# A six-layer shifted-token transformer on eight cores: the same operations issued in another order on four engines

**Profiler page.** How to read it: one execution, slowest core, us unless ns; L and a number is a source line. 1 busy time by engine, 2 the same in 40 slices (tenths; PEclk the granted TensorE clock), 3 DMA queues, 4 the chain that set the end, 5 groups by cost and what they waited for, 6 DMA issues and landing times.

```text
span 271.2 us, 7671 instructions; the slowest of 8 cores (270.1 to 271.2 us)
## 1 busy us (share of the span) xinstructions
PE 253.7 (94%) x2646; PEld 176.7 (65%) x2646; DVE 231.4 (85%) x585; ACT 192.5 (71%) x354; POOL 162.9 (60%) x182
## 2 busy tenths in 40 slices
PE   8979899998999999999999999999999999998785
PEld 8735676576676577576667667567567567566564
DVE  5798988998998998998998998998998998897624
ACT  6758578588588588588578578678678677678532
POOL 6779393586386387387387377378378377457000
PEclk9999999999999999999999999999999999999999
DMA  6944625805624714723824634823733712303200
GB/s 151 281 147 109 163 84 127 193 17 126 148 80 98 191 49 112 172 69 86 180 73 99 162 92 93 167 75 79 174 101 82 201 56 69 89 4 74 66 10 12
DMA packets 18039, 29.58 MB, mean 109 GB/s; under 512 B 3024, under 2 KB 5328, under 8 KB 18000
## 3 DMA queue, kind: packets, MB, share of 16 engines
q1 hardware_dynamic: 17712, 28.95, 43.1%
q10 hardware_dynamic: 288, 0.13, 0.2%
HBM read 17.14 MB, written 0.13 MB: 64 GB/s over the span
## 4 chain that ended last, share of the span: by engine, by line
PE 58%; DVE 12%; issue 6%; ACT 5%; POOL 3%; ACTq 0%; DVEq 0%; POOLq 0%
PE proj L1324 21%; PE turn L1310 12%; PE mix L1403 8%; PE ffn L1425 7%; PE score L1371 4%; PE score L1358 2%; ACT gate L636 2%; DVE gate L951 2%; POOL rcos L436 1%; DVE hT L977 1%; POOL qkr L443 1%; DVE root L816 1%; DVE peak L879 1%; PE stats L1434 1%; ACT L630 1%
## 5 line engine op out<-in xcount | busy, mean ns | idle before, releaser
L1324 PE MATMUL proj<-wqkv,x_attn 128*128 128x512 f32 x144 | 76.7, 617 | 2.0 <-ACT sq L560 0.5
L436 POOL TENSOR_TENSOR rcos<-rcos,rsin 128x512 f32<-128x512 f32 x24 | 30.5, 1272 | 27.6 <-DVE rsin L857 21.3
L452 POOL TENSOR_TENSOR rsin<-q_raw,tables 128x512 f32<-128x512 f32 x24 | 30.5, 1271 | 22.3 <-ACT q_raw L567 22.3
L459 POOL TENSOR_TENSOR rcos<-rcos,rsin 128x512 f32<-128x512 f32 x24 | 30.5, 1272 | 14.3 <-DVE root_h L820 11.3
L560 ACT ACTIVATE sq<-proj 128x512 f32<-128x512 f32 x48 | 28.2, 599 | 11.4 <-PE proj L1324 6.8
L848 DVE TENSOR_TENSOR rcos<-proj,tables 128x512 f32<-128x512 f32 x48 | 33.0, 688 | 3.6 <-ACT sq L560 2.1
L1310 PE MATMUL turn<-ident,qkr 128*128 128x128 f32 x192 | 30.1, 280 | 2.1 <-POOL qkr L443 0.9
L834 DVE TENSOR_REDUCE ssum<-sq 128x16 f32<-128x1024 f32 x24 | 29.2, 1217 | 3.0 <-ACT sq L560 2.7
L466 POOL TENSOR_TENSOR qkr<-rcos,rnorm 128x512 f32<-128x512 f32 x24 | 25.0, 1043 | 10.5 <-issue 8.4
L1403 PEld LDWEIGHTS mix<-v,pT 128*32 128x32 f32 x768 | 19.8, 109 | 17.5 <-ACT pT L610 10.3
L443 POOL TENSOR_TENSOR qkr<-rcos,rnorm 128x512 f32<-128x512 f32 x24 | 25.0, 1042 | 10.1 <-issue 7.4
(11 more groups left out here) (118 smaller groups left out, 482.9 us busy)
## 6 DMA issues: line engine op xcount, KB each, us to landing
wqkv<-in_Wqkv_dram SPq DMA_DIRECT2D x36, 256.0 KB, 5.2
v<-vn SPq DMA_DIRECT2D x72, 128.0 KB, 2.4
wo<-in_Wo_dram SPq DMA_DIRECT2D x12, 256.0 KB, 5.2
v<-vn SPq DMA_DIRECT2D x36, 64.0 KB, 2.0
w<-in_W_dram SPq DMA_DIRECT2D x6, 342.0 KB, 5.7
w<-in_W_dram SPq DMA_DIRECT2D x6, 192.0 KB, 6.0
rotary<-in_rotary_dram SPq DMA_DIRECT2D x2, 160.0 KB, 6.5
rotary<-in_rotary_dram SPq DMA_DIRECT2D x2, 128.0 KB, 4.8
```

The costliest lines, as they stand in the source:

```text
L436: nc.gpsimd.tensor_tensor(rcos[:, h, K], rcos[:, h, K], rsin[:, h, K], ALU.add).then_inc(k_added[h], 1)
L452: nc.gpsimd.tensor_tensor(halves(rsin[:, h, Q]), halves(q_raw[:, h])[:, :, ::-1, :], rotary_table(u, Q, 1), ALU.mult).then_inc(q_rotated_s ...
L459: nc.gpsimd.tensor_tensor(rcos[:, h, Q], rcos[:, h, Q], rsin[:, h, Q], ALU.add).then_inc(q_added[h], 1)
L1324: nc.tensor.matmul(proj_bank[h if i == V else i][:, :], x_attn[:, tokens(u)], wqkv[:, layer(u) % 2, h, i], start=True, stop=True).then_inc ...
```

**Starting point.**

| | us |
|---|---|
| median of 3 runs (lowest, highest) | 274.61 (273.79, 274.83) |
| the profiled execution | 273.13 |
| its span, slowest core | 271.2 |
| TensorE busy | 253.7 (94%) |
| VectorE busy | 231.4 (85%) |
| ScalarE busy | 192.5 (71%) |
| GpSimd busy | 162.9 (60%) |

**Reference program.**

```python
for i in range(6):
    # attention: x @ Wqkv, l2norm, scales, rotary tables, windowed softmax, @ Wo
    x = attn_layer(shift_tokens(x), Wqkv[i], q_scale[i], k_scale[i], Wo[i]) + x
    # feed-forward: layer norm, W1 (value, gate), a * gelu(gate), W2
    x = ffn_layer(shift_tokens(x), ln_g[i], ln_b[i], W1[i], b1[i], W2[i], b2[i]) + x
...
x = x + first_attention(xn) + stack(xn)
```

**Change tried.** The calls on TensorE, VectorE, ScalarE and GpSimd stand in another order, in the first units, in the loop over the middle ones and in the last units; the loops now also cover units that had lists of their own. In thirteen functions the waits stand in another order. Every operation, buffer and bank is the same, and so is their number. In the TensorE list the unread matmuls of the end are issued behind the last `narrow` instead of between the steps of the last feed-forward block. Cut to the middle loops, the end on TensorE and examples of the waits:

```diff
@@ -431,14 +431,14 @@
 
             def add_keys(u, h):
                 if live(u):
+                    pool.wait_ge(k_rotated_sin[h], u + 1)
                     pool.wait_ge(rotated_cos[K][h], u + 1)
-                    pool.wait_ge(k_rotated_sin[h], u + 1)
                     nc.gpsimd.tensor_tensor(rcos[:, h, K], rcos[:, h, K], rsin[:, h, K], ALU.add).then_inc(k_added[h], 1)
...
@@ -484,65 +484,41 @@
                 for part in (*COSINES, *SINES):
                     table(0, i, part)
...
-            for s in range(3, 11):
-                rotate_queries(s - 1, 0)
-                add_queries(s - 1, 0)
-                norm_keys(s - 1, 0)
-                rotate_queries(s - 1, 1)
+
+            for s in range(1, 11):
                 add_queries(s - 1, 1)
-                norm_queries(s - 1, 0)
-                inverse_root(s - 2)
+                add_keys(s - 1, 1)
                 norm_queries(s - 1, 1)
-                add_keys(s - 1, 1)
                 norm_keys(s - 1, 1)
+                add_keys(s, 0)
                 layer_tables(s - 1)
-                add_keys(s, 0)
-
-            rotate_queries(10, 0)
-            add_queries(10, 0)
-            norm_keys(10, 0)
-            rotate_queries(10, 1)
+                rotate_queries(s, 0)
+                add_queries(s, 0)
+                norm_keys(s, 0)
+                rotate_queries(s, 1)
+                norm_queries(s, 0)
+                inverse_root(s - 1)
+
...
 
             def square(u, h, i):
                 if live(u):
+                    if i == K:
+                        act.wait_ge(k_rotated_sin[h], u + 1)
+                        act.wait_ge(rotated_cos[K][h], u + 1)
                     act.wait_ge(proj_done[i][h], u + 1)
                     wait_unit_before(act, summed[h], u)
-                    if i == K:
-                        act.wait_ge(rotated_cos[K][h], u + 1)
-                        act.wait_ge(k_rotated_sin[h], u + 1)
                     nc.scalar.activation(sq[:, h, i], proj_bank[i][:, :], ACT.Square).then_inc(squared[i][h], 1)
 
             def copy_queries(u, h):
...
-            for s in range(2, 10):
+
+            for s in range(2, 12):
+                numerators(s - 2, 1)
+                copy_queries(s - 1, 0)
+                probs_out(s - 2, 1)
+                mixed_out(s - 2, 0)
+                square(s - 1, 1, Q)
+                mixed_out(s - 2, 1)
+                copy_queries(s - 1, 1)
+                square(s - 1, 1, K)
+                load_table(s - 2, ACT.Gelu)
+                square_centred(s - 2)
+                value_out(s - 1, 0)
+                key_out(s - 1, 0)
+                value_out(s - 1, 1)
+                query_out(s - 1, 0)
+                gelu(s - 2, 0)
+                gelu(s - 2, 1)
+                gelu(s - 2, 2)
+                load_table(s - 2, ACT.Exp)
+                query_out(s - 1, 1)
                 numerators(s - 1, 0)
                 key_out(s - 1, 1)
                 probs_out(s - 1, 0)
                 square(s, 0, K)
                 square(s, 0, Q)
-                numerators(s - 1, 1)
-                copy_queries(s, 0)
-                probs_out(s - 1, 1)
-                mixed_out(s - 1, 0)
-                copy_queries(s, 1)
-                mixed_out(s - 1, 1)
-                square(s, 1, Q)
-                square(s, 1, K)
-                load_table(s - 1, ACT.Gelu)
-                square_centred(s - 1)
-                key_out(s, 0)
-                value_out(s, 1)
-                query_out(s, 0)
-                value_out(s, 0)
-                gelu(s - 1, 0)
-                gelu(s - 1, 1)
-                gelu(s - 1, 2)
-                query_out(s, 1)
-                load_table(s - 1, ACT.Exp)
-
...
                     wait_unit_before(dve, h_ready, u * NF)
                     nc.vector.tensor_tensor(gate[0:PART], by_part(stat_bank, 0), spread_scale(), ALU.mult).then_inc(gates_scaled, 1)
@@ -970,8 +898,8 @@
 
             def gated(u, f):
                 if live(u):
+                    dve.wait_ge(gate_ready, u * NF + f + 1)
                     dve.wait_ge(values_scaled, u + 1)
-                    dve.wait_ge(gate_ready, u * NF + f + 1)
                     dve.wait_ge(value_bias_ready, layer(u) + 1)
                     at = VALUES + f * (P + 1)
                     nc.vector.scalar_tensor_tensor(hT[0:PART, f], ffn_bank[0:PART, at:at + P], b1[0:PART, layer(u), 0, f:f + 1],
...
             add_folded(1, 1)
 
-            for s in range(3, 10):
+            for s in range(3, 11):
                 scale_gates(s - 2)
                 scale_values(s - 2)
                 add_folded(s - 2, 0)
@@ -1161,72 +1082,35 @@
                 below_peak(s - 1, 0)
                 add_ffn(s - 2)
                 denominators(s - 1, 0)
+                rotate_sin(s, 0)
                 rotate_cos(s, 0, K)
-                rotate_sin(s, 0)
-                reciprocals(s - 1, 0)
                 peaks(s - 1, 1)
                 below_peak(s - 1, 1)
+                reciprocals(s - 1, 0)
                 sum_squares(s, 0)
                 normalise(s - 1, 0)
+                inverse_norms(s, 0, (0,))
+                rotate_cos(s, 0, Q)
+                inverse_norms(s, 0, (1,))
                 denominators(s - 1, 1)
-                inverse_norms(s, 0, (0, 1))
+                inverse_norms(s, 0, (2,))
                 reciprocals(s - 1, 1)
-                inverse_norms(s, 0, (2,))
-                rotate_cos(s, 0, Q)
                 inverse_norms(s, 0, (3,))
                 normalise(s - 1, 1)
+                inverse_norms(s, 0, (4,))
+                rotate_sin(s, 1)
+                inverse_norms(s, 0, (5,))
                 rotate_cos(s, 1, K)
-                inverse_norms(s, 0, (4, 5, 6, 7))
-                rotate_sin(s, 1)
+                inverse_norms(s, 0, (6, 7))
                 rotate_cos(s, 1, Q)
                 add_attention(s - 1)
                 sum_squares(s, 1)
-                inverse_norms(s, 1, (0,))
                 scale_channels(s - 1)
                 variance_eps(s - 1)
-                inverse_norms(s, 1, (1, 2, 3, 4, 5))
+                inverse_norms(s, 1, (0, 1, 2, 3, 4, 5, 6, 7))
                 add_folded(s - 1, 1)
-                inverse_norms(s, 1, (6, 7))
                 spread_out(s - 1)
...
 
@@ -1363,8 +1239,11 @@
                 if not live(u):
                     return
                 t = u % TILES
+                if h == 1:
+                    pe.wait_ge(k2_ready[1], (u + 1) * 2)
                 pe.wait_ge(qT_ready[h], u + 1)
-                pe.wait_ge(k2_ready[h], (u + 1) * 2)
+                if h == 0:
+                    pe.wait_ge(k2_ready[0], (u + 1) * 2)
                 for p in range(PAIRS):
                     for w in range(TWIN):
...
-            for s in range(2, 10):
+
+            for s in range(2, 12):
+                mix(s - 2, 0)
+                turn_probs(s - 2, 1, (s - 2, 0, PROBS))
+                project(s - 1, 1, K, (s - 1, 0, K))
+                mix(s - 2, 1)
+                turn_mixed(s - 2, 0, (s - 2, 1, PROBS))
+                project(s - 1, 1, Q, (s - 1, 0, Q))
+                turn_mixed(s - 2, 1, (s - 2, 0, MIXED))
+                project_out(s - 2, 0)
+                project_out(s - 2, 1)
+                project(s - 1, 0, V, (s - 1, 1, K))
+                centre(s - 2)
+                mask(s - 1, 0)
+                turn_keys(s - 1, 0, (s - 2, 1, K))
+                variance(s - 2)
+                project(s - 1, 1, V, (s - 1, 1, Q))
+                widen_gates(s - 2)
+                spread_root(s - 2)
+                turn_queries(s - 1, 0, (s - 1, 0, K))
+                widen_values(s - 2)
+                score(s - 1, 0)
+                turn_queries(s - 1, 1, (s - 1, 0, Q))
+                narrow(s - 2, 0)
                 narrow(s - 2, 1)
                 narrow(s - 2, 2)
+                mask(s - 1, 1)
                 turn_keys(s - 1, 1, (s - 1, 1, Q))
-                mask(s - 1, 1)
+                turn_probs(s - 1, 0, (s - 2, 1, MIXED))
                 project(s, 0, K, (s - 1, 0, V))
-                turn_probs(s - 1, 0, (s - 2, 1, MIXED))
                 score(s - 1, 1)
                 project(s, 0, Q, (s - 1, 1, V))
-                mix(s - 1, 0)
-                mask(s, 0)
-                turn_probs(s - 1, 1, (s - 1, 0, PROBS))
-                project(s, 1, K, (s, 0, K))
-                mix(s - 1, 1)
-                turn_mixed(s - 1, 0, (s - 1, 1, PROBS))
-                project(s, 1, Q, (s, 0, Q))
-                turn_mixed(s - 1, 1, (s - 1, 0, MIXED))
-                project_out(s - 1, 0)
-                project_out(s - 1, 1)
-                project(s, 0, V, (s, 1, K))
-                turn_keys(s, 0, (s - 1, 1, K))
-                centre(s - 1)
-                project(s, 1, V, (s, 1, Q))
-                variance(s - 1)
-                widen_gates(s - 1)
-                turn_queries(s, 0, (s, 0, K))
```

(184 more changed lines are left out.)

190 lines of the change are left out of this document (23 added, 167 removed).

**Predicted.** TensorE was taken to bound the middle, busy 21.28 of 22 us. 274.6 - 1 (middle units) - 1 (last unit) = 272.6, rounded up to 272.9 us for the first units' doubt; 8 times in 10 between 269.5 and 276.5.

**Effect.** Slower: a run takes 12.9% more time than it did.

The kernel after takes 309.74 us (309.62 to 309.96), before 274.6 us (273.8 to 274.8): 1.129 times the time, 95% interval 1.126 to 1.132, or 35 us more. (A fourth run of before, 287.8 us, was disturbed and is left out.) All cores lose alike, 305.6 to 308.0 us of span.

What follows compares the result with a forecast made beforehand.

Steps and rivals of the forecast that it cites:

- The step that failed: Middle loop, second half of the queries: norm ends roughly 1 us later, transpose stands still some 0.6 us, mostly absorbed.
- It was to be hidden: Middle loop: most of the transpose's 0.6 us stall eats the last feed-forward matmul's 0.37 us wait, since that waits for VectorE.
- The new orders of TensorE and GpSimd: Middle loop: more work ahead of the probabilities' transpose, variance root earlier; net 0 to 0.25 us per unit, about 1 overall.
- The last unit: Key copy no longer behind the 1.28 us table load, 0.97 us of unread matmuls off the chain; about 1 us won.
- The first units: First units of the kernel: taken as even, within 1 us either way; forecast rounded up to 272.9 us for this doubt.
- The rival named for a slower kernel: Query transpose stall not absorbed, ten units pay 0.3 us each, nothing won at end: 277.6 us; slower by over 0.5%: 0.23.

**Why the prediction was wrong.**

The prediction was 272.9 us, with 269.5 to 276.5 as its range; the kernel takes 309.7.

**The main cause of the 35 us: small VectorE steps now start while GpSimd runs a 1.27 us operation, and wait for its end.** The inverse norm takes eight VectorE steps of 0.17 us. After the change GpSimd does two adds right behind the variance root, when VectorE does these steps for the second half of the heads; a step that starts inside an add is shown for 1.29 us, the next for 1.20, and both end within 0.03 us of the add. Over the kernel the eight groups of steps grow from 42 to 72 us of VectorE's time. With only GpSimd's two adds back in their old places the kernel took 289.7 us, 20 less; with only the adds moved, in the kernel before, that one took 294.3, 20 more. With no order changed, but GpSimd waiting until the steps are done, the steps fell to 0.18 and 0.17 us and the kernel took 291.5, 18 less. So it is the overlap, not the order or the operands of the steps. Of the 20 us, 12 are what TensorE's lower clock costs, which comes behind the waits that the overlap brings.

The Trainium skill, page "SBUF — State Buffer", section "Who interferes with whom", says that a VectorE instruction with two SBUF inputs contends with a GpSimd instruction that reads SBUF, through a port the two share; by its "Summary: rules for kernel authors" the one that comes second is blocked until the first is done. For operations on 128x512 the trace agrees: the slowed steps with two inputs read SBUF twice, while the 1.22 us sum of squares, a reduction, and the 0.69 us products out of PSUM keep their times beside GpSimd's adds. The steps with one tensor input (the floor and the first guess, 0.66 and 0.96 us when slowed) fit the remark of the same section of the Trainium skill that a `tensor_scalar` may take both ports. One measurement differs from that rule of the Trainium skill: GpSimd's power of one number per partition (0.55 us) reads SBUF too, and steps with two SBUF inputs that start beside it keep their 0.17 to 0.18 us. That a port is the reason is the Trainium skill's; the runs show only the overlap and its price.

**The step that failed** was the one about the second half of the queries. It said that the adds, now between the variance root and the norm of the queries, make that norm about 1 us late and the transpose behind it stand still for 0.6 us, and that most of this hides in the 0.37 us wait of the last feed-forward matmul. The queue was read rightly, and by itself it fits: of the 1.07 us that the transpose stands still in a middle unit, 0.54 us are left without GpSimd's wait for the inverse norms, near the 0.6 us forecast. The rest was missed:

- *It had no term for VectorE's steps: it took them at 0.17 us wherever they run.* The trace of before already had the sign: of the steps, with medians of 0.175 us, single ones took 0.55 to 0.97 us, and one of 0.45 us began at 142.29 under a GpSimd norm that ended at 142.71, and ended 0.03 us behind it. In a middle unit of the kernel after, GpSimd stands 0.53 us waiting for `rnorm`, the inverse norm, after its adds (0.84 us in the first), and the stall comes to 1.07 us (1.66 in the first).
- *It was to be hidden, because the feed-forward matmul waits for VectorE in any case.* The gates hang on the same VectorE queue, so they came late too: counted from the matmul that centres the unit's layer norm, 5.4 us against 3.5 with GpSimd waiting. The wait of that matmul stayed, at 0.37 us, on top of the stall.
- *It had no term for the clock.* Behind the stall, and 2 us in which TensorE is about three quarters busy, the granted clock falls to 0.50 for some 3 us, on the first projection of the next unit. With unread matmuls of 1.56 us in the stall the clock stayed at 1.00 and the kernel took 297.4 us: the half clock costs 12 of the 35 us. The Trainium skill, page "TensorE: Matmul & The Clock Gate", Part 1, has 2.4 GHz for a busy and 1.2 GHz for an idle TensorE; the 1.00 and 0.50 of this trace are in that ratio.

**VectorE's own order was taken as neutral, and it is not.** It lays steps of the first half over GpSimd's operations as well, 0.66 and 0.85 us where they took 0.17, and the second normalisation of the mixed values is late, for which TensorE waits 0.83 us a unit. That order alone, in the kernel before, took 281.9 us against 274. With it put back beside the adds the kernel took 278.5 us, 11 less than with the adds alone. That these 11 us too come from the overlap is read off the timeline; no run kept VectorE's order and took the overlap away.

**The new orders of TensorE and GpSimd were to win 0 to 0.25 us a unit, net.** With GpSimd's adds and VectorE's loop as before, and TensorE's and ScalarE's orders as after, a middle unit takes 20.4 us against 20.5: the low end of that, and of no weight.

**The last unit was to win about 1 us.** The feed-forward block of the last unit won 0.7 us, from its centring to the end, with the unread matmuls out of its way; that part held, though not on every core: with GpSimd's adds and VectorE's loop put back, one core of eight got the lower clock in this block, which took it 8.76 us instead of 7.92, and that core set the time. In the kernel before, where the unread matmuls stand between the steps, none did. The units ahead of it lost more: 1 us from unit 10 to 11, and 1.7 us from 9 to 10 even with the two middle orders back. **The first units were to be even within 1 us;** up to unit 2 they lose 2.8 us with the same orders back, 2.0 of them where TensorE waits for GpSimd's variance root in units 0 and 1. What in the lists for first and last units costs these 5.5 us of span was not isolated.

**The rival named for a slower kernel** was the right place at a tenth of its size: a stall that is not absorbed, 0.3 us for ten units, 277.6 us. It was 3.5 us a unit: in one of them 1.4 us more of TensorE's busy time, about what the lower clock costs, and 2.0 us more of its idle time, 1.07 at the query transpose and 0.83 at that of the mixed values.

So 309.7 us is 274.6, and 20 for GpSimd's order (with most of the clock's loss in it), 11 for VectorE's, 4 for the rest.

**What to carry to other kernels.**

Before an order of calls is changed, lay the small VectorE operations that read SBUF against the GpSimd operations that will run beside them: each that starts inside one can cost as much as what is left of it. An operation with a median of 0.17 and a maximum of 0.97 us in the trace of before is the sign that a kernel has this and that its order avoids it for the most part. On a TensorE that is busy for 19.79 us of a unit of 20.51, price a stall with the queues behind the late engine and with the clock, since here 2.0 us more idle time became 3.4 us; a wait that makes GpSimd start later can make the kernel faster.

**What the runs showed of the hardware.**

- A VectorE step of 0.17 us that starts while GpSimd works on a 128x512 tensor in SBUF does not end before that operation. In the traces of all eight kernels (slowest cores) there are 307 such steps of over 0.22 us, up to 1.29; each starts inside a GpSimd operation and ends 0.03 to 0.04 us behind it, and those that start inside one and stay short start in its last 0.19 us. GpSimd's adds stay at 1.27 us. VectorE's reductions (1.22 us) and its products out of PSUM (0.69 us) are not touched.
- GpSimd's power of one number per partition (0.55 us) does not do this: in the kernel with the added wait, steps of 0.17 to 0.18 us run beside it.
- After an idle stretch of 1.07 us, followed by a wait of 0.37 us, the granted clock fell to 0.50; in the kernel with the added wait it stayed at 1.00 after 1.57 us with no second wait and fell after 1.98 us. With GpSimd's adds moved in the kernel before, the same idle stretch of 1.66 to 1.68 us stands in eight units, and the clock fell behind six of them. The idle time alone does not tell whether the clock falls.
